# High and low parts of W between the copies and turns of the raw convolutions; operands and the maximum of x made during the second half of W

**Trace summary.** The page is one execution under the profiler, slowest core; times in us unless marked ns, Lnnn a source line. Parts: engine busy times, 40 slices in busy tenths (PEclk is TensorE's granted clock), DMA queues, the critical chain, the costliest instruction groups (busy, mean ns, idle before and its releaser), DMA issues.

```text
span 1533.0 us, 20401 instructions
## 1 busy us (share of the span) xinstructions
PE 1485.1 (97%) x8011; PEld 775.2 (51%) x8011; DVE 1131.5 (74%) x1744; ACT 498.9 (33%) x627; POOL 122.6 (8%) x140
## 2 busy tenths in 40 slices
PE   6999987999999999999999999999999999999997
PEld 5446633544555545555455555555455555544443
DVE  7877798876977887778877887778877887752221
ACT  3665633233333342233322333233232333220000
POOL 1510020000100000010100000010100001010000
PEclk9999998999999999999999999999999999999999
DMA  9996686675766767577766867577766867667797
GB/s 380 330 375 230 225 308 238 231 274 208 268 227 250 277 234 281 213 263 279 261 240 230 294 225 275 210 272 264 260 240 232 302 229 273 220 240 259 274 387 294
DMA packets 82718, 405.21 MB, mean 264 GB/s; under 512 B 9120, under 2 KB 9120, under 8 KB 62144
## 3 DMA queue, kind: packets, MB, share of 16 engines
q1 hardware_dynamic: 75616, 383.18, 68.4%
q0 software_dynamic: 6432, 19.57, 4.1%
q10 hardware_dynamic: 576, 1.16, 0.2%
HBM read 338.79 MB, written 65.09 MB: 263 GB/s over the span
## 4 chain that ended last, share of the span: by engine, by line
PE 80%; DVE 5%; DMA 2%; issue 1%; ACT 0%; DVEq 0%; ACTq 0%
PE out_ps L1520 22%; PE out_ps L1511 22%; PE out_ps L1513 22%; PE conv_ps L1436 9%; PE out_ps L1453 2%; DMA ring<-w_blocks_scratch 2%; PE mix_ps L1509 1%; DVE ops L1012 1%; PE mix_ps L1516 1%; DVE ops L963 0%; DVE ops L984 0%; DVE front L1142 0%; DVE front L1145 0%; DVE front L1144 0%; DVE tiles L1089 0%
## 5 line engine op out<-in xcount | busy, mean ns | idle before, releaser
L1511 PE MATMUL out_ps<-ring,ops 128*128 128x512 f16 x1680 | 637.5, 379 | 4.6 <-DMA ring<-w_blocks_scratch 4.6
L1513 PE MATMUL out_ps<-ring,ops 128*128 128x512 f16 x1680 | 637.8, 380 | 0.0
L1520 PE MATMUL out_ps<-ring,ops 128*128 128x512 f16 x1680 | 636.6, 379 | 0.0
L1089 DVE SCALAR_TENSOR_TENSOR tiles<-out_ps,oinv,tiles 128x512 f32<-128x512 f32 x210 | 157.2, 749 | 227.1 <-PE out_ps L1453 115.1
L1520 PEld LDWEIGHTS out_ps<-ring,ops 128*128 128x128 f16 x1680 | 164.7, 98 | 199.3 <-issue 1.9
L1511 PEld LDWEIGHTS out_ps<-ring,ops 128*128 128x128 f16 x1680 | 163.7, 97 | 192.2 <-issue 6.5
L1513 PEld LDWEIGHTS out_ps<-ring,ops 128*128 128x128 f16 x1680 | 163.9, 98 | 131.6
L781 ACT ACTIVATE cv<-conv_ps,es 128x512 f32<-128x512 f32 x104 | 71.5, 687 | 488.0 <-PE conv_ps L1436 488.0
L1436 PE MATMUL conv_ps<-front,g_sp 128*128 128x256 f16 x1248 | 155.7, 275 | 13.0 <-DVE front L1153 13.0
L792 ACT ACTIVATE front<-front,scl 128x1024 f16<-128x1024 f32 x104 | 113.7, 1141 | 157.4 <-DVE front L1145 157.4
L764 ACT ACTIVATE ops<-y,scl 128x1024 f16<-128x1024 f32 x105 | 116.4, 1139 | 120.6 <-PE out_ps L1453 51.9
(11 more groups left out here) (149 smaller groups left out, 1219.6 us busy)
## 6 DMA issues: line engine op xcount, KB each, us to landing
ring<-w_blocks_scratch SPq DMA_DIRECT2D x111, 2048.0 KB, 8.7
tiles<-in_xr SPq DMA_DIRECT2D x124, 256.0 KB, 6.7
out<-tiles SPq DMA_DIRECT2D x124, 256.0 KB, 5.7
xq<-in_xq SPq DMA_DIRECT2D x29, 1026.5 KB, 5.2
w_blocks_scratch<-ops SPq DMA_DIRECT2D x16, 1024.0 KB, 6.3
ring<-in_wq SPq DMA_DIRECT2D x12, 1024.0 KB, 14.5
w_blocks_scratch<-ops SPq DMA_DIRECT2D x16, 768.0 KB, 5.0
y<-in_xq SPq DMA_DIRECT2D x2, 1026.5 KB, 8.0
```

The lines of the kernel that those rows point to most:

```text
L1089: nc.vector.scalar_tensor_tensor(tile, out_ps[:, bank(G, p, i, pr), :], oinv[:, pair_no(G, pr), p:p + 1], tile, ALU.mult, ALU.add).then_in ...
L1511: nc.tensor.matmul(out_ps[:, bk, :], yh, w_ring[:, b % RING, k, 0], start=(fresh and k == 0), stop=False, skip_group_check=True)
L1513: nc.tensor.matmul(out_ps[:, bk, :], yh, w_ring[:, b % RING, k, 1], start=False, stop=False, skip_group_check=True)
L1520: ins = nc.tensor.matmul(out_ps[:, bk, :], yl, w_ring[:, b % RING, k, 0], start=False, stop=(k == KH - 1), skip_group_check=True)
```

**Timings so far.**

| what | value |
|---|---|
| time, median of 3 runs | 1536.66 us (1536.22 to 1540.16) |
| the profiled execution: its own time, its span | 1534.84 us, 1533.0 us |
| TensorE busy over the span | 1485.1 us, 97% |
| VectorE busy over the span | 1131.5 us, 74% |
| ScalarE busy, GpSimd busy | 498.9 us, 122.6 us |
| TensorE busy in the first 260 us | 227.5 us |
| TensorE busy and granted clock, 200 to 220 us | 14.10 of 20 us, 0.91 |
| TensorE busy and granted clock, 220 to 240 us | 12.54 of 20 us, 0.87 |
| VectorE busy, 120 to 140 us and 200 to 220 us | 11.08 and 19.66 of 20 us |
| TensorE's wait for the last transpose of sample 1, before its first quad at 39.1 us | 5.6 us |
| TensorE's wait for the stack of the adapters (`stack_t`), before 254.7 us | 3.1 us |
| mean of `low_op` on VectorE, of `high_op` on ScalarE | 1275 ns, 1139 ns |

**Reference program.**

```python
# x (32, 128, 2048), cond_128 (32, 128), conv weight (128, 32, 9), ffn weight W (2048, 2048)
out = lax.conv_general_dilated(x, weight, window_strides=(1,), padding=[(4, 4)],
                               dimension_numbers=('NCH', 'OIH', 'NCH'), feature_group_count=4)
out = out + jnp.einsum('nd,od->no', c, c_weight)[:, :, None] + bias[None, :, None]
...
y = jnp.einsum('bsd,od->bso', out, W) + ffn_bias
lo = jnp.einsum('bsr,bor->bso', jnp.einsum('bsd,brd->bsr', out, A), Bw) * LORA_SCALE
...
x = x + y + jnp.where(use_lora, lo, 0.0)
```

**Change tried.** The amount of TensorE work is the same. What moves is the order in which ScalarE, VectorE and GpSimd do theirs, up to the third product slot of the first group:

- The maxima of quads 4 and 7 are taken by ScalarE (`bound_w`) and not VectorE. The split of the adapter's A, on both engines, and the low part of one half of the conv weights on VectorE go from the start to the time between the two halves of W. `low_w2(7)` stands ahead of the evictions of the first half.
- The raw convolutions of samples 3, 4, 5 follow quads 8, 9, 11 (before: 8, 10, 12), and the high and low parts of the next quad stand between their groups.
- Of the first group's operands, (pair 0, product 3) and (0, 2), their sums, (pair 1, product 0) and the sums that follow it, and the maximum of sample 6's x are made at quads 11 to 14. The first two sums of pair 1 are VectorE's and no longer GpSimd's. (0, 5) of pair 0 is made before the first slot.
- Places in SBUF change so that these may be written earlier, and some waits with them.

```diff
-OP_ORDER = [[0, 1, 3, 4, 6, 2, 5], [0, 1, 3, 6, 4, 2, 5]]
+
+OP_ORDER = [[0, 1, 3, 2, 4, 6, 5], [0, 1, 3, 4, 6, 2, 5], [0, 1, 3, 6, 4, 2, 5]]
+
+RAW_AT = (8, 9, 11)
...
-        wo_b = [ops[:, 22528 + 4096 * b:22528 + 4096 * (b + 1)].rearrange("p (i s n) -> p i s n", i=4, s=2)
+        wo_b = [ops[:, 26624 - 4096 * b:30720 - 4096 * b].rearrange("p (i s n) -> p i s n", i=4, s=2)
-        scrap, scrap_y = ops[:, 30720:31744], ops[:, 31744:32256]
+        scrap = cv[:, 2]
...
-        def tile_of(G, i):
-            return (i - G) % TILES
+        def tile_of(G, pr, i):
+            return (i - G - pr) % TILES
...
-        def source(pr, i):
-
+        def source(G, pr, i):
+
+            if (G, pr, i) == (0, 0, 2):
+                return front32[:, 2048:3072]
             s, h = {0: (0, 0), 1: (0, 1), 3: (1, 0), 6: (1, 1), 2: (1, 1), 4: (0, 0), 5: (0, 1)}[i]
             return y_half(2 * pr + s, h)
...
                 if j == 9:
+                    sp.wait_ge(conv_done, 16)
+                    load_x(5)
                     for q in range(4):
                         sp.wait_ge(evac, q + 1)
                         store_tile(-1, 0, 0, q)
                 if j == 10:
                     for q in range(4):
                         load_tile(0, 0, 0, q)
-                    sp.wait_ge(conv_done, 16)
-                    load_x(5)
                 if j == 12:
+                    sp.wait_ge(conv_done, 24)
+                    load_x(6)
                     blocks_written(0)
                     load_block(0)
                 if j == 13:
-                    sp.wait_ge(conv_done, 24)
-                    load_x(6)
+                    for q in range(4):
+                        load_tile(0, 0, 1, q)
                 if j == 14:
                     load_block(1)
                 if j == 15:
                     sp.dma_start(ring[:, 16384:20480], wsc_d[W_AT[2], :, 0:4096]).then_inc(s_ring[2], 16)
-                    for q in range(4):
-                        load_tile(0, 0, 1, q)
             for q in range(4):
                 n, cols = where(-1, 1, q, 0)
                 sp.wait_ge(evac, 5 + q)
@@ -636,16 +641,12 @@
             for s in range(2):
                 pool.wait_ge(out_done, 2 * s + 2)
                 gather_b(s, 1, s)
+            pool.wait_ge(tt_ready, 2)
+            for s in (2, 3):
+                gather_b(sample(0, s), 0, s)
             for pr in range(2):
                 col(ycol(pair_no(0, pr)), PM_Y0 + pr)
             col(X0 + RAW, pm_x(RAW))
-            pool.wait_ge(op_low[1], op_no(0, 1, 0) + 1)
-            pool.wait_ge(yt_ready, conv_no(sample(0, 3), GROUPS - 1) + 1)
-            nc.gpsimd.tensor_tensor(y_half(2, 0), y_half(2, 0), y_half(3, 0), ALU.subtract).then_inc(op_sum[1], 1)
-            nc.gpsimd.tensor_tensor(y_half(3, 0), y_half(3, 0), y_half(3, 1), ALU.add).then_inc(op_sum[1], 1)
-            pool.wait_ge(tt_ready, 2)
-            for s in (2, 3):
-                gather_b(sample(0, s), 0, s)
             for s in (0, 1):
                 pool.wait_ge(out_done, 4 + 2 * s + 2)
                 gather_b(sample(0, s), 0, s)
...
             def sum_raw(n, g):
                 act.wait_ge(ye_ready, conv_no(n, g) + 1)
+                if conv_no(n, g) == conv_no(FIRST, 0):
+                    act.wait_ge(wsum_ready, 16)
                 if conv_no(n, g) > conv_no(FIRST, 0):
                     act.wait_ge(ysum_ready, conv_no(n, g) - conv_no(FIRST, 0))
-                nc.scalar.activation(scrap_y.bitcast(BF16), cv[:, conv_no(n, g) % 2], ACT.Abs,
+                nc.scalar.activation(scrap[:, 0:J // 2].bitcast(BF16), cv[:, conv_no(n, g) % 2], ACT.Abs,
                                      accum_out=ysum[:, n - FIRST, g:g + 1]).then_inc(ysum_ready, 1)
 
             def sum_w(j):
...
@@ -745,23 +748,22 @@
                     else:
                         act.wait_ge(out_done, 8)
                 elif G == 0:
-                    if i < 2:
+                    if i in (1, 2):
                         act.wait_ge(s_wo_a[0], 16 * QUADS // 2)
-                    if i in (1, 2):
+                    if i in (2, 3):
                         act.wait_ge(s_wo_a[1], 16 * QUADS // 2)
-                    if i in (3, 4):
+                    if i in (4, 5):
+                        act.wait_ge(s_wo_b[1], 16 * QUADS // 2)
+                    if i == 6:
                         act.wait_ge(s_wo_b[0], 16 * QUADS // 2)
-                    if i in (5, 6):
-                        act.wait_ge(s_wo_b[1], 16 * QUADS // 2)
                 elif (G, i) == (1, 0):
-                    act.wait_ge(wsum_ready, 16)
-                    act.wait_ge(ysum_ready, 16)
+                    act.wait_ge(s_wo_b[0], 16 * QUADS // 2)
...
             copy_raw(1, 1)
-            act.wait_ge(as_ready, 1)
-            nc.scalar.activation(a_sp[:, :, 0, :], a_raw.rearrange("p (k r) -> p k r", r=AR), ACT.Identity,
-                                 scale=scl[:, AX_:AX_ + 1]).then_inc(ah_ready, 1)
+            bound_w(4)
+            copy_raw(1, 2)
             bound_w(5)
-            copy_raw(1, 2)
             copy_raw(1, 3)
             bound_w(6)
+            bound_w(7)
...
@@ -826,28 +827,43 @@
                 copy_raw(2, g)
                 sum_raw(2, g)
             high_w2(7)
-            for g in range(2, GROUPS):
-                copy_raw(2, g)
-                sum_raw(2, g)
+            act.wait_ge(as_ready, 1)
+            nc.scalar.activation(a_sp[:, :, 0, :], a_raw.rearrange("p (k r) -> p k r", r=AR), ACT.Identity,
+                                 scale=scl[:, AX_:AX_ + 1]).then_inc(ah_ready, 1)
+            copy_raw(2, 2)
+            sum_raw(2, 2)
+            high_w1(8)
+            copy_raw(2, 3)
+            sum_raw(2, 3)
             for j in range(8, QUADS):
-                high_w1(j)
-                if j > 8:
+                if j > 8 and j - 1 not in RAW_AT:
+                    high_w1(j)
                     high_w2(j - 1)
-                if j in (8, 10, 12):
-                    for g in range(GROUPS):
-                        copy_raw(j // 2 - 1, g)
-                        sum_raw(j // 2 - 1, g)
-                if j == 11:
+                if j in RAW_AT:
+                    n = 3 + RAW_AT.index(j)
+                    copy_raw(n, 0)
+                    sum_raw(n, 0)
+                    high_w1(j + 1)
+                    copy_raw(n, 1)
+                    sum_raw(n, 1)
+                    high_w2(j)
+                    for g in (2, 3):
+                        copy_raw(n, g)
+                        sum_raw(n, g)
+                if j == 10:
                     high_op(0, 0, 0)
                     high_op(0, 0, 1)
+                if j == 11:
+                    high_op(0, 0, 3)
+                if j == 12:
+                    high_op(0, 0, 2)
                 if j == 13:
-                    high_op(0, 0, 3)
-            high_op(0, 1, 0)
+                    high_op(0, 1, 0)
             high_op(0, 0, 4)
             high_op(0, 0, 6)
+            high_op(0, 1, 1)
             high_w2(15)
-            high_op(0, 1, 1)
-            high_op(0, 0, 2)
+            high_op(0, 0, 5)
...
@@ -865,9 +881,8 @@
                 if G == 0:
                     if t == 1:
                         high_op(0, 1, 3)
-                        high_op(0, 0, 5)
+                        high_op(0, 1, 6)
                     if t == 2:
-                        high_op(0, 1, 6)
                         high_op(0, 1, 4)
                         high_op(0, 1, 2)
                     if t == 5:
...
-                    dve.wait_ge(op_low[pr], op_no(G, pr, 6) + 1)
+                    if (G, pr) != (0, 0):
+                        dve.wait_ge(op_low[pr], op_no(G, pr, 6) + 1)
                     dve.wait_ge(op_sum[pr], 4 * G + 2)
-                    ins = nc.vector.tensor_tensor(a22, a22, a11, ALU.subtract)
+                    ins = nc.vector.tensor_tensor(source(G, pr, 2), a22, a11, ALU.subtract)
                 else:
                     dve.wait_ge(op_low[pr], op_no(G, pr, 1) + 1)
                     dve.wait_ge(op_sum[pr], 4 * G + 3)
-                    ins = nc.vector.tensor_tensor(a12, a12, a22, ALU.subtract)
+                    ins = nc.vector.tensor_tensor(a12, a12, source(G, pr, 2), ALU.subtract)
...
                     dve.wait_ge(xl_ready, 2 * unit_no(G, m))
+                else:
+                    dve.wait_ge(op_low[0], op_no(0, 0, 2) + 1)
+                    dve.wait_ge(op_sum[0], 4)
                 base = 2 * h * XGROUP
...
             transpose_raw(0, 3)
-            nc.vector.scalar_tensor_tensor(g_sp[:, 1, 0:2].rearrange("p c g m -> p c (g m)"), g_raw[:, 0:SHIFTS:2],
-                                           scl[:, GX:GX + 1], g_sp[:, 0, 0:2].rearrange("p c g m -> p c (g m)"),
-                                           ALU.mult, ALU.subtract).then_inc(gl_ready, 1)
             w_max(3)
-            transpose_raw(1, 0)
-            w_max(4)
-            transpose_raw(1, 1)
```

(111 more changed lines are left out.)

2 lines of the change are left out of this document (1 added, 1 removed).

**Outcome.** New time over old: 1.0031, so close to no change.

| what | value |
|---|---|
| before, median of 20 runs | 1536.18 us (1532.38 to 1543.19) |
| after, median of 20 runs | 1541.09 us (1536.47 to 1544.35) |
| ratio after to before | 1.0031, 95% interval 1.0021 to 1.0042 |
| the profiled executions: their own time, their span | before 1534.84, 1533.0 us; after 1538.45, 1536.6 us |

The changed kernel is slower by 0.31%, some 4.8 us. Each kernel of the experiments was timed beside runs of the kernel before of its own (medians 1534.76 us for the first four, 1535.23 us for the last two, 1536.18 us here), so kernels of different series are compared by their ratios to it, and a trace is that of one execution. The two profiled executions differ by 3.6 us, and all of it has arisen by 263 us.

The account below looks back on a forecast made before the run. In the first 260 us TensorE was taken to wait at a few places for VectorE's queue. The first product 9.3 us later, less 7.3 us won back after it, gave about +2 us: 1539 us, between 1530 and 1545.

Parts of the forecast that it names:

- The 1 us that the prediction added there: From quad 8 to the first product: 1 us added to 3 and 5.3, making that product start about 9 us later.

Follow-up runs that it names:

- the new start alone: Kernel before with only the part of the change up to quad 8, second half as before: 1542.31 us, ratio 1.0040.
- the old start: Order of before up to quad 8; with the changed second half 1532.79 us, ratio 0.9992; without the bias-row loads too, 1532.73 us, ratio 0.9976.

**Why the size was wrong where the direction was right.**

The prediction was 1539 us, some 2 us over before, as the sum of three terms: quad 8 (the first piece of the second half of W) later by 3 us net, the stretch from there to the first product longer by 6.3, and the stretch behind shorter by 7.3. Measured were 1541.09 us against 1536.18 (ratio 1.0031, interval 1.0021 to 1.0042), and in the profiles +5.9, +6.3 and -8.1, which make +4.0. The direction held, and so did the second term; the third was a little small, and the first was half of what it was.

**The main cause of the measured outcome is the new order up to quad 8.** Alone on the old kernel it took 1542.31 us (ratio 1.0040, interval 1.0025 to 1.0056). The rest of the change alone took 1532.79 us (0.9992, 0.9980 to 1.0005), although TensorE's wait of 12 us before the first product, the largest gap of the changed kernel, was still in it. That wait is paid for by what comes behind it: from quad 8 to VectorE's fifth eviction of a product this kernel took 137.6 us and the kernel before 140.6. The loss up to quad 8 is not paid for: behind the new start alone the old second half took 142.6 us.

**The first quad was forecast 1.6 us earlier and was 2.3; but the prediction took the gain as kept, and that was the step that failed.** TensorE worked through quads 0 to 7, was still 2.8 us ahead at 101.7 us, and then stood waiting for the copy of sample 2's convolution, which ScalarE makes after it has summed quad 15. ScalarE began on quad 15 at 109.89 us before and at 110.96 after. The whole gain was swallowed and 1.1 us more. The trace of the kernel before had the sign: ScalarE was waiting 2.5 us for quad 15's transfer there, so a gain of TensorE is kept only as far as that transfer comes earlier too.

**Quad 15 comes later with the new start, through the transfers.** Its load was issued only 0.4 us earlier (97.44 us against 97.87), though the load of quad 14 was issued 2.8 us earlier: between them ScalarE waited 2.53 us for a store of W's parts to land before it could write the next part, a wait that it did not have there before. From the issue to ScalarE's start on it quad 15 then took 13.5 us and not 12.0. From 60 to 80 us the transfer engines were full in all kernels, but moved 7.45 and 7.48 MB with the old start and 6.42 to 6.71 MB in four kernels with the new one. Nine loads of bias rows by GpSimd, in pieces of 32 bytes, have a part in the delay. Leaving them out, with the first evictions ahead in both cases, brought the new start from 75.6 to 72.0 us between quad 0 and ScalarE's start on quad 15, while the old start stayed at 69.7 and 69.5; each is one trace. In the times it was 1.0013 and 0.9986 of before with the new start, 0.9992 and 0.9976 with the old one, and that one start gains more than the other is not clear of the noise. The Trainium skill, "DMA: Bandwidth & Descriptors", section "Specifications", asks for transfers of 512 bytes or more to reach full rate; without these loads both starts moved some 30 GB/s more (351 and 408 GB/s, with them 321 and 374), which agrees in direction. How much one such packet costs was not measured alone, and the packets under 512 bytes were nearly as many under both starts (465 and 466 against 486 to 496), so their number is not what sets the starts apart. Loading 1 MB of x, issued at 37.7 us, behind quad 15 and not ahead of it gained nothing (1539.25 us, ratio 1.0038).

**What VectorE does between ScalarE's first copy and the end of the first evictions was right.** By the forecast the low part of quad 7 (`low_w2(7)`), A's split and the evictions end at 122.8 us, 10.7 us after the copy that began at 112.1. In the changed kernel it was 10.8 us (113.2 to 124.0). What was wrong is the instant from which it counts. The prediction put that copy 1.6 us earlier than before, and it came 1.1 us later, with quad 15. These 2.7 us are nearly all that the first term lacked: it said 3 us, and quad 8 started 5.9 us later.

**The clock was not in the sum, and stands behind the same wait.** After TensorE's wait of 6.07 us for the copies the granted clock was 0.72 from 110 to 122 us, against 1.00 behind the old wait of 2.25 us, and the same two groups of sample 2's convolution took 8.12 us and not 5.43. In the changed kernel this is hidden: TensorE was through at 122.1 us and still waited 1.96 for the evictions. It shows once the evictions are put ahead. That kernel took 1536.85 us (ratio 1.0013, interval 1.0001 to 1.0024), by the ratios 2.8 us less than the changed one, while quad 8 came only from 124.08 to 122.63 us, for the late quad and the slow convolution now set it. With the old start quad 8 started at 117.05 us, 5.6 us before that: 3.5 us are the later start of the convolution, 2.1 its slower run.

**The second half: right.** From the first evictions to the second 101 us were counted, and 101 us it was (124.0 to 225.1), against 95.7 before; the wait was forecast as 11 us and was 12.05. The 1 us that the prediction added there is right too: before, the first evictions had ended at 117.2 us and quad 8, held by the convolution, started 1 us behind them. VectorE had idle time of 4.9 us each before it could sum quads 9 and 10, and no work was there to fill it; behind the last raw convolution it had more than TensorE.

**Behind the first product: right in kind, a little small.** The clock was not in this term either: behind the wait of 12 us it was 0.69 from 223.3 to 232.0 us, where before it was 0.83 from 211.2 to 220.0, so the long wait did cost something, and the stretch gave 8.1 us back all the same. The wait before the first split convolution fell from 7.46 to 2.65 us (forecast 3.2), and that for the adapter stack from 3.07 to 0.77. The steps of `combine`, VectorE's sums over x for sample 6's convolution, went from 2.84 to 0.68 us once GpSimd's sums were gone. In the kernel with the new start alone, where GpSimd's sums ran a little later, `combine` was short and two sums of y took 3.38 and 3.19 us in its place (1.2 us elsewhere). The Trainium skill, "SBUF — State Buffer", section "SBUF: two separate sides", says that GpSimd and a VectorE instruction with two inputs in SBUF share a port pair that one of them holds for a whole instruction; 3.38 us beside a GpSimd instruction of 2.36 us, for work of 1.2 us, agrees with that.

**What stays open:** what lowers the bytes from 60 to 80 us behind the new start (without the bias rows it was still 351 GB/s against 408), and whether the small fetches really do more harm there than behind the old start. GpSimd issued the last thirteen of its row loads from 60.9 to 67.1 us before and from 64.7 to 70.9 after; no run moved them against the stores of W's parts. The late quad and the lower clock behind it were told apart by traces only, and no run had one without the other. What the earlier maxima and the later splits do to the transfers was not run apart either.

**What to carry to other kernels.**

Before counting an earlier start as a gain, follow it to the next thing that waits for a transfer: where an engine already idles for a landing, all that comes sooner is idled away there, and a longer wait can cost clock on top. A long wait on TensorE isn't by itself a loss when the work that made it has been taken from the next stretch; compare the times of a later common event, not the waits. And transfer engines at full share can move 10 to 14% less in one order of the work than in another (6.42 to 6.71 MB against 7.45), so read their bytes, not their share.

**What the runs showed of the hardware that was not expected.**

- At a share over 1.0 in all kernels, the transfers from 60 to 80 us moved 7.45 and 7.48 MB in the two kernels with the old start and 6.42 to 6.71 MB in the four with the new one.
- A wait of TensorE of 5.6 to 6.4 us before sample 2's last groups came with a granted clock of 0.72 in the window from 110 to 122 us (four kernels), one of 4.5 us with 0.86 (the new start alone), one of 1.5 to 2.3 us with 1.00 (three kernels). The two groups behind it took 7.5 to 8.1 us, 7.1 and 5.4.
- GpSimd's sums of 1024 elements lengthened the VectorE sums that ran beside them: `combine`'s from 0.68 to 2.84 us in one order, y's from 1.2 to 3.38 us in another.
